# A two-layer graph network: an eighth weight set in the 64-expert layer, and a rearranged stretch ahead of it

### What does this kernel compute?

```python
h = jnp.einsum('nhk,nkf->nhf', weightings, aggregated).reshape(n, D) + conv_bias   # k = 12, 4 of them segment_max
mean = jax.ops.segment_sum(h, batch, num_segments=G) / counts[:, None]              # one graph: mean over all nodes
hc = h - gn_mean_scale * mean[batch]
var = jax.ops.segment_sum(hc * hc, batch, num_segments=G) / counts[:, None]
out = relu(gn_weight * hc * jax.lax.rsqrt(var[batch] + EPS) + gn_bias)
...
x = x + out + mixer_output
xf = _layernorm(x)                                       # 625 x 256
topk_logits, topk_idx = jax.lax.top_k(xf @ Wr + br, 2)   # 64 experts
gates = jax.nn.softmax(topk_logits, axis=1)
for e in range(64):                                      # W1 256x512, W2 512x256, all float32
    y = jax.nn.relu(xf @ W1[e] + b1[e]) @ W2[e] + b2[e]
    out = out + combine[:, e:e + 1] * y
```

### Which lines change?

The ring gets an eighth set, made of the memory of `ya` with `yb` and of `xn` with `weights`; its first half is asked for when `xn` is turned-ready (`norm_ready` 11), its second when `xn` has been stored. In the graph part VectorE only multiplies the four parts; TensorE adds them to `ya` by products with the identity, and ScalarE copies the sum back. ScalarE squares. The norm, its turning and the router's product are done in two groups, tiles 0 to 2 and 3 to 4. Some small VectorE operations after the router are merged, dropped, or moved behind the placing. Cut to its core (semaphore bookkeeping left out):

```diff
-        xn = sb("xn", [TP, NT, D])
+        xn_weights = sb("xn_weights", [128, NT * D + NT * NH * NK + N + 1])
+        xn = xn_weights[0:TP, 0:NT * D].rearrange("p (t d) -> p t d", t=NT)
+        weights = xn_weights[:, NT * D:]
...
-        ya = sb("ya", [TP, NT, D])
-        yb_all = sb("yb", [128, NT, D])
+        yab = sb("yab", [128, 2 * NT * D])
+        ya = yab[0:TP, 0:NT * D].rearrange("p (t d) -> p t d", t=NT)
+        yb_all = yab[:, NT * D:2 * NT * D].rearrange("p (t d) -> p t d", t=NT)
...
+        ew.append([pair[:, 0:2048].rearrange("p (e n) -> p e n", e=2) for pair in (yab, xn_weights)])
...
+        weighed = [arena[0:TP, at:at + 4 * D] for at in (17408, 18688)]
...
             sp.wait_ge(c_out, 16)
-            for s in range(2, RING):
+            for s in range(2, RING - 1):
                 sp.dma_start(ew[s][0], w1v[s]).then_inc(ew1_loaded[s], 16)
-                if s < RING - 1:
+                if s < RING - 2:
                     sp.dma_start(ew[s][1], w2v[s]).then_inc(ew2_loaded[s], 16)
+            sp.wait_ge(norm_ready, 11)
+            sp.dma_start(ew[RING - 1][0], w1v[RING - 1]).then_inc(ew1_loaded[RING - 1], 16)
             sp.wait_ge(xn_stored, 64)
+            sp.dma_start(ew[RING - 1][1], w2v[RING - 1]).then_inc(ew2_loaded[RING - 1], 16)
             sp.wait_ge(spots_out, 4)
-            sp.dma_start(ew[RING - 1][1], w2v[RING - 1]).then_inc(ew2_loaded[RING - 1], 16)
+            sp.dma_start(ew[RING - 2][1], w2v[RING - 2]).then_inc(ew2_loaded[RING - 2], 16)
...
+            def column_sums(t):
+                return pe.matmul(ps[:, 2, 0:D], ones[0:TP, :], ya[:, t, :], start=(t == 0), stop=(t == NT - 1))
+
+            def weighted_sum(t):
+                pe.wait_ge(mx_out, t + 1)
+                if t >= 2:
+                    pe.wait_ge(c_out, 12 + t - 2)
+                pe.matmul(ps[0:TP, 6 + t % 2, 0:D], ident[0:TP, 0:TP], ya[:, t, :], start=True, stop=False)
+                for k in range(4):
+                    m = pe.matmul(ps[0:TP, 6 + t % 2, 0:D], ident[0:TP, 0:TP],
+                                  weighed[t % 2][:, k * D:(k + 1) * D], start=False, stop=(k == 3))
+                m.then_inc(mx_mm, 1)
...
+                for t in range(NT + 1):
+                    if t < NT:
+                        weighted_sum(t)
+                    if t:
+                        pe.wait_ge(c_out, 12 + t - 1)
+                        m = column_sums(t - 1)
+                cproduct(m)
...
             for t in range(NT):
-                pe.wait_ge(c_out, 12 + t)
-                m = pe.matmul(ps[:, 2, 0:D], ones[0:TP, :], ya[:, t, :], start=(t == 0), stop=(t == NT - 1))
-                if t < NT - 1:
-                    keep_running(6, 5)
-            cproduct(m)
-            for t in range(NT):
-                pe.wait_ge(c_out, 17 + t)
+                pe.wait_ge(l_exp, KD + 1 + t)
                 m = pe.matmul(ps[:, 3, 0:D], ones[0:TP, :], yb[:, t, :], start=(t == 0), stop=(t == NT - 1))
             cproduct(m)
             pe.wait_ge(c_out, 21)
-            keep_running(44, 5)
-            pe.wait_ge(c_out, 22)
-
-            turn(xn, norm_ready, 10)
-            keep_running(4, 5)
+            keep_running(36, 5)
+            for g, (t0, t1) in enumerate(HALVES):
+                pe.wait_ge(norm_ready, 10 + g)
+                for j in range(KD):
+                    for t in range(t0, t1):
+                        m = pe.transpose(ps[:, 3 * g + j, (t - t0) * TP:(t - t0 + 1) * TP],
+                                         xn[:, t, j * 128:(j + 1) * 128], ident[0:TP, 0:TP])
+                m.then_inc(tr_mm, 1)
+                if g == 0:
+                    keep_running(12, 5)
+            turns["halves"] = ntr[0]
+            ntr[0] += 1
             turned()
-            router(E1, wr1, xnT)
+            route_tiles(E1, wr1, xnT, 0, HALVES[0][1])
+            ntr[0] += 2
+            turned()
+            m = route_tiles(E1, wr1, xnT, *HALVES[1])
+            m.then_inc(r_mm, 1)
+            moe["r"] += 1
...
+                    act.wait_ge(mx_mm, t + 1)
+                    nc.scalar.copy(ya[:, t, :], ps[0:TP, 6 + t % 2, 0:D]).then_inc(c_out, 1)
                 act.nop()
+            for t in range(NT):
+                act.wait_ge(c_out, 17 + t)
+                nc.scalar.activation(yb[:, t, :], ya[:, t, :], ACT.Square).then_inc(l_exp, 1)
             sqrt_of(gmean[:, :], gmean[:, :], 13)
-            sqrt_of(rstd[:, :], rstd[:, :], 14)
-            act.wait_ge(norm_ready, 10)
+            for g, (t0, t1) in enumerate(HALVES):
+                sqrt_of(rstd[:, t0:t1], rstd[:, t0:t1], 14 + g)
+                act.wait_ge(tr_mm, turns["halves"] + g + 1)
+                if g == 0:
+                    nc.scalar.copy(xnT[:, :, 0:t1 * TP], ps[:, 0:2, 0:t1 * TP]).then_inc(tr_copied, 1)
+                else:
+                    nc.scalar.copy(xnT[:, 1, t0 * TP:N], ps[:, 4, 0:(t1 - t0) * TP]).then_inc(tr_copied, 1)
...
+            def block_ends(nb):
+                mark(v.tensor_scalar(step128[:, 0:nb], iota_f[0:TP, 0:nb], 128.0, 128.0, ALU.mult, ALU.add))
+
             def place(nb, count, held_by=None):
                 each = spot_f.unsqueeze(2).to_broadcast([TP, 2 * NT, nb])
                 cols = spot_col[:, :, 0:nb]
-                done(v.tensor_scalar(step128[:, 0:nb], iota_f[0:TP, 0:nb], 128.0, None, ALU.mult))
                 done(tt(cols, each, step128[:, 0:nb].unsqueeze(1).to_broadcast([TP, 2 * NT, nb]), ALU.is_ge))
                 done(v.tensor_reduce(spot_blk, cols, AX.X, ALU.add))
-                done(v.tensor_scalar(spot_blk, spot_blk, -1.0, None, ALU.add))
...
-                    weigh_largest(t)
+                    if t >= 2:
+                        dve.wait_ge(mx_mm, t - 1)
+                    tt(weighed[t % 2].rearrange("p (k h f) -> p k h f", k=4, h=NH), *largest_factors(t), ALU.mult
+                       ).then_inc(mx_out, 1)
+                dve.sem_inc(dchain, 3 * NT)
+                step.n += 3 * NT
                 dve.nop()
 
             dve.wait_ge(c_mm, 11)
             done(v.scalar_tensor_tensor(out=gmean[:, :], in0=ps[:, 2, 0:D], scalar=1.0 / N,
                                         in1=row("gnms", 128), op0=ALU.mult, op1=ALU.mult))
-            everywhere = gmean[0:TP, :].unsqueeze(1).to_broadcast([TP, NT, D])
             dve.wait_ge(btab_stored, 16 * NT)
             for t in range(NT):
-                done(tt(ya[:, t, :], ya[:, t, :], gmean[0:TP, :], ALU.subtract))
-                tt(yb[:, t, :], ya[:, t, :], ya[:, t, :], ALU.mult).then_inc(c_out, 1)
+                tt(ya[:, t, :], ya[:, t, :], gmean[0:TP, :], ALU.subtract).then_inc(c_out, 1)
+            dve.wait_ge(c_out, 21)
             dve.wait_ge(c_mm, 12)
             done(v.tensor_scalar(gmean[:, :], ps[:, 3, 0:D], 1.0 / N, EPS, ALU.mult, ALU.add))
             v.reciprocal(gmean[:, :], gmean[:, :]).then_inc(var_ready, 1)
             nsq[0] += 1
             dve.wait_ge(rstd_ready, nsq[0])
             done(tt(gmean[:, :], gmean[:, :], row("gnw", 128), ALU.mult))
-            done(tt(ya[:, :, :], ya[:, :, :], everywhere, ALU.mult))
-            done(tt(ya[:, :, :], ya[:, :, :], row("gnb").unsqueeze(1).to_broadcast([TP, NT, D]), ALU.add))
-            v.scalar_tensor_tensor(out=x[:, :, :], in0=ya[:, :, :], scalar=0.0, in1=x[:, :, :], op0=ALU.max,
-                                   op1=ALU.add).then_inc(c_out, 1)
-            dve.wait_ge(c_out, 22)
-
-            layernorm(xn, x)
-            turn(xnT)
+            def group_scale(t0, t1):
+                done(tt(ya[:, t0:t1, :], ya[:, t0:t1, :], gmean[0:TP, :].unsqueeze(1).to_broadcast([TP, t1 - t0, D]),
+                        ALU.mult))
+
+            def group_add(t0, t1):
+                done(tt(ya[:, t0:t1, :], ya[:, t0:t1, :], row("gnb").unsqueeze(1).to_broadcast([TP, t1 - t0, D]),
+                        ALU.add))
+                done(v.scalar_tensor_tensor(out=x[:, t0:t1, :], in0=ya[:, t0:t1, :], scalar=0.0, in1=x[:, t0:t1, :],
+                                            op0=ALU.max, op1=ALU.add))
+
+            def group_spread(t0, t1):
+                for t in range(t0, t1):
+                    mark(v.bn_stats(stats[:, t, :], x[:, t, :]))
+                step.wait()
+                for t in range(t0, t1):
+                    mark(v.bn_aggr(mv[:, t, :], stats[:, t, :]))
+                step.wait()
+                done(v.tensor_scalar(rstd[:, t0:t1], mv[:, t0:t1, 1:2].rearrange("p t o -> p (t o)"), EPS, None,
+                                     ALU.add))
+                v.reciprocal(rstd[:, t0:t1], rstd[:, t0:t1]).then_inc(var_ready, 1)
+                nsq[0] += 1
+
+            def group_norm(t0, t1):
+                dve.wait_ge(rstd_ready, nsq[0])
+                for t in range(t0, t1):
+                    m = v.tensor_scalar(xn[:, t, :], x[:, t, :], mv[:, t, 0:1], rstd[:, t:t + 1],
+                                        ALU.subtract, ALU.mult)
```

(61 more changed lines are left out.)

### What does the profiler show before the change?

The page is one execution under the profiler, slowest core; times in us unless marked ns, Lnnn a source line. Parts: engine busy times, 40 slices in busy tenths (PEclk is TensorE's granted clock), DMA queues, the critical chain, the costliest instruction groups (busy, mean ns, idle before and its releaser), DMA issues.

```text
span 889.6 us, 13820 instructions
## 1 busy us (share of the span) xinstructions
PE 725.7 (82%) x5097; PEld 518.4 (58%) x5097; DVE 464.4 (52%) x1104; ACT 166.7 (19%) x371; POOL 224.8 (25%) x237
## 2 busy tenths in 40 slices
PE   2466887998999858999987888766868899998882
PEld 1354586887898637999944656533424355554441
DVE  7435878847558472311135366698487633332223
ACT  0310231322400012333310022111100022221110
POOL 4000000000000000433301777777010234443210
PEclk9997979999999966999999899988988999999995
DMA  3350110000000045899826456565329399999962
GB/s 106 94 174 1 36 60 1 1 1 1 1 2 2 1 166 177 276 326 312 269 96 241 111 150 174 153 188 162 97 84 371 114 310 403 403 403 402 404 260 88
DMA packets 82273, 147.32 MB, mean 166 GB/s; under 512 B 10413, under 2 KB 54989, under 8 KB 82195
## 3 DMA queue, kind: packets, MB, share of 16 engines
q1 hardware_dynamic: 67622, 115.08, 36.2%
q0 software_dynamic: 11408, 28.34, 11.0%
q10 hardware_dynamic: 3165, 2.88, 0.9%
HBM read 128.25 MB, written 21.47 MB: 168 GB/s over the span
## 4 chain that ended last, share of the span: by engine, by line
PE 56%; DVE 19%; DMA 9%; issue 3%; SPq 2%; POOL 1%; ACT 1%; DVEq 1%; POOLq 0%; ACTq 0%
PE ps L1249 6%; PE ps L1263 5%; PE ps L1046 5%; PE ps L1542 5%; PE ps L1410 5%; PE ps L1565 4%; PE ps L1073 4%; PE ps L901 4%; DVE arena L1819 3%; DVE arena L2609 3%; DMA rows<-in_L_ffn_W_dram 2%; DMA arena<-in_L_ffn_W_dram 2%; PE ps L1019 2%; PE ps L1075 2%; DVE ya L1819 2%
## 5 line engine op out<-in xcount | busy, mean ns | idle before, releaser
L739 POOL DMA_INDIRECT big<-xn_rows,spots x46 | 45.4, 987 | 405.1 <-DVE spots L2234 372.0
L1073 PE MATMUL ps<-big 125*128 125x144 bf16 x825 | 90.6, 237 | 12.7 <-issue 6.5
L1819 DVE TENSOR_TENSOR arena<-arena,ps 125x400 f32 x110 | 58.0, 527 | 79.3 <-PE ps L1075 66.4
L1073 PEld LDWEIGHTS ps<-big 125*128 125x128 bf16 x825 | 81.6, 104 | 17.9 <-DVE big L1819 8.7
L1075 PE MATMUL ps<-big 125*128 125x64 bf16 x825 | 88.5, 201 | 1.8 <-issue 1.8
L1075 PEld LDWEIGHTS ps<-big 125*128 125x128 bf16 x825 | 79.7, 103 | 7.8 <-issue 4.9
L1819 DVE TENSOR_TENSOR big<-ps,b1cols 128x512 f32<-128x512 f32 x32 | 22.1, 692 | 108.3 <-PE ps L1551 108.3
L2609 DVE TENSOR_TENSOR_SCAN arena<-arena,ps 128x512 f32<-128x512 bf16 (+1 forms) x41 | 51.6, 1259 | 40.3 <-PE ps L1428 31.3
L1410 PE MATMUL ps<-arena,kept 125*128 125x512 bf16 (+1 forms) x225 | 56.3, 410 | 17.4 <-DVE arena L2609 16.1
L857 PE MATMUL ps<-zerob 128*128 128x512 bf16 x267 | 68.5, 412 | 0.9 <-DVE big L2365 0.9
L803 POOL DMA_INDIRECT mixw<-btab,srcs x56 | 55.4, 990 | 48.0 <-DMA btab<-yb 31.2
(11 more groups left out here) (393 smaller groups left out, 1191.4 us busy)
## 6 DMA issues: line engine op xcount, KB each, us to landing
arena<-in_L_ffn_W_dram SPq DMA_DIRECT2D x64, 1024.0 KB, 13.3
arena<-in_L_ffn_W_dram POOLq DMA_DIRECT2D x12, 1024.0 KB, 6.7
rtab<-arena SPq DMA_DIRECT2D x40, 256.0 KB, 3.6
arena<-new_node SPq DMA_DIRECT2D x40, 128.0 KB, 3.1
rows<-in_L_ffn_W_dram SPq DMA_DIRECT2D x4, 1024.0 KB
mixw<-in_L_ffn_W_dram SPq DMA_DIRECT2D x4, 1024.0 KB, 20.9
turned<-in_L_ffn_W_dram SPq DMA_DIRECT2D x4, 1024.0 KB, 19.7
kept<-in_L_ffn_W_dram SPq DMA_DIRECT2D x4, 1024.0 KB, 19.9
```

The source lines that it names most:

```text
L1073: pe.matmul(psflat[:, at:at + K2 * WIN], ohs[:, s, u, t * TP:t * TP + 128], pieces[:, 0:K2 * WIN], start=first and t % 2 == 0, stop=False, ...
L1819: return v.tensor_tensor(out, p, q, op)
```

### What were the times without the change?

| | |
|---|---|
| time, median of 3 (lowest to highest) | 893.28 us (889.51 to 894.78) |
| the profiled execution: its time, its span | 891.35 us, 889.6 us |
| DVE finishes the last tile of `ya` | 661.7 us |
| sum over the nodes done, first step of the norm | 662.5 us |
| squares summed | 668.4 us |
| scale, add, add x of all tiles (1.49 us each) | 671.6 to 676.1 us |
| `xn` written, router's logits start on DVE | 680.8 us, 686.4 us |
| first gather of expert rows issued | 703.5 us |
| first expert product | 709.1 us |
| weight transfers end (busy share falls from 1.03) | about 858.5 us |
| a pair of experts on TensorE, unhindered (777.08 to 781.59) | 4.5 us |
| a pair from about 810 to 822 us | 5.9 us |
| last expert product ends | 867.7 us |

### Faster or slower?

New time over old: 0.9934, so faster.

The changed kernel takes 886.88 us (median of 5, 884.38 to 888.61) against 891.88 us before (median of 5, 889.51 to 894.78): a ratio of 0.9934 with a 95% interval of 0.9905 to 0.9963. It is faster, by 5.0 us. The profiled execution has a span of 884.6 us against 889.6 us.

What follows compares the result with a forecast made beforehand. The weight stream at 403 GB/s was taken to bound the expert layer's end, by its bytes and its beginning. 5.2 us from the eighth set and 6.0 us ahead of the loop, 11.2 us off 893.3, gave 882.1 us; range 877 to 888.

Steps and rivals of the forecast that it cites:

- What bounds the loop, and what the eighth set gives there: Expert loop: bound by its weight stream at 403 GB/s; 2.1 MB brought earlier makes that stream 5.2 us shorter.
- It costs nothing there: From 686 to 700 us, ahead of the loop: DMA only 0.28 busy, so loading the eighth set costs nothing.
- The stretch up to the places: From the tile sums through norm, router and small operations: shorter by 6.0 us in sum.
- the tile sums: Graph part: adding on TensorE takes 2.6 us a tile against 3.15 before, with a copy behind; gain about 1.3 us.
- the squares on ScalarE: Norm: five squares of 0.42 us leave VectorE, a last square and its wait come in; gain about 1.7 us.
- the two groups with turning and router: Norm to router: four of ten transposes, half the copies, two fifths of the router's 2.40 us stay behind; 2.2 us net.
- what follows the router: Small operations merged and moved: gain 0.8 us.
- All work from the last tiles' sums to the first gather is one chain, and the loop's stream shifts with it: Ahead of the expert loop: the 6.0 us saved there would make the loop's stream begin earlier.
- its strongest way to a slower kernel: Lower TensorE clock, and xn's store queued behind the eighth set's first half: costs 12 to 15 us, about 896 us; 0.03 slower.
- The lower clock: Ahead of the loop, as a risk: TensorE's new float32 products and fillers take twice as long before every tile and group.
- the 6.0 us of the front: Stretch ahead of the first gather: 1.3 us sums, 1.7 squares, 2.2 groups, 0.8 small operations, all reaching the loop's beginning.

### Why was the prediction right in direction and too large?

It forecast 882.1 us, 11.2 us less than the 893.3 us of the page before. Measured side by side were 891.9 us before and 886.9 us after, 5.0 us less. The time lies in the range of 877 to 888 us; the gain is under half of the one forecast.

**What bounds the loop, and what the eighth set gives there: right.** The forecast was that the expert loop is bound by its weight stream at 403 GB/s and that one set of 2.1 MB less in it is worth 5.2 us. This is the main cause of the measured gain. In the two profiled executions the stretch from the loop's second weight request to the end took 172.07 us before and 166.28 us after. Two kernels that differ by that set alone, both with the requests from set 5 on held back until `xn` was stored, took 886.99 us with seven sets and 882.77 us with eight, and this stretch was 170.79 and 166.56 us in them. One thing stays open: the set added by itself to the kernel before gave 889.2 us, a ratio of 0.9988 (0.9967 to 1.001), with a trace that shows 5.6 us less behind the second request and five of twelve timed runs that were above 890 us.

**"It costs nothing there": this step failed.** The load of the eighth set was put at nothing because the DMA engines were only 0.28 busy from 686 to 700 us. That share was for the most part the store of `xn`: alone it ran at 121 GB/s and a share of 0.34 until about 698 us. The set's first half was asked for at 679.51 us, ahead of the store, and its second half at 700.21 us, beside the first gathers. With everything changed but the eighth set the kernel took 887.65 us (ratio 0.9962 against the changed kernel's 0.9934), and its trace asked for the loop's second transfer 3.0 us sooner. So the set gave 5.0 us in the loop and cost about 3.0 us ahead of it.

**The stretch up to the places: right.** It runs to the moment at which the nodes' places in the experts' lists are known, and the forecast was 6.0 us less. Measured were 7.5 us: 1.49 us in the tile sums (forecast 1.3), and 6.02 us from their end to the places. Of the latter, the squares on ScalarE gave 1.97 us (from the first step of the norm to the sum of squares read: 662.52 to 668.41 us before, 662.10 to 666.02 us after; forecast 1.7), the two groups with turning and router 1.61 us (668.41 to 686.36 against 666.02 to 682.36; forecast 2.2), and what follows the router 2.43 us (686.36 to 702.60 against 682.36 to 696.17; forecast 0.8). The groups gave less because not two fifths but all of the router's products came behind the last turning (2.30 us from 680.02 us). What follows the router gave more by TensorE's clock, which no term of the sum had: 24 products of zeros in front of a real one took 7.03 us before, at a granted clock of 0.57, and 5.34 us after, at 1.00. That is 1.7 of the 2.43 us, and by it the total came out above the 6.0 us.

**"All work from the last tiles' sums to the first gather is one chain, and the loop's stream shifts with it": this step failed.** Two chains end in the first gather: that of the places, and the store of the normalized `xn` to memory, from which the gather reads. Before, the store was in by 698 us and the places known at 702.6 us, so the second chain couldn't be seen in the waits. The change shortened the first chain and lengthened the second, by a 1,024 KB transfer in front of it. In the changed kernel the places were written at 696.17 us, the store was in at 700.18 us (680.53 plus 19.65), and the gather was issued at 700.45 us. The prediction had named this very queue as part of its strongest way to a slower kernel, and had given it no place in the likeliest sum. What was lost, from the marks in the timelines, is 7.2 us:

| | before | after | lost |
|---|---|---|---|
| places to first gather (waits for the store) | 0.95 us | 4.28 us | 3.3 us |
| first gather to first expert product (comes with two weight transfers) | 6.74 us | 8.91 us | 2.2 us |
| first product to the second weight request (product at the lower clock) | 7.24 us | 8.96 us | 1.7 us |

That the store is the cause of the first line was shown by a kernel that asks for six weight transfers only when the store is in or later, where the changed kernel does so with two: the store took 12.3 us, the gather was issued 0.96 us after the places, and the time was 882.77 us (ratio 0.991 to the kernel before). A kernel that only put the eighth set's load behind the store got its gather 2.24 us sooner and no less time: 886.1 us (ratio 0.9939 against the changed kernel's 0.9934). It lost 0.6 us of them between gather and first product (9.54 us, three weight transfers beside it) and 2.0 us behind it, where two expert products instead of one ran at the lower clock. That the weight transfers are what lengthens the second line is read from the traces and not isolated: the stretch was 6.36 and 6.74 us in the two kernels with one transfer under way beside the gathers, and 7.43 to 9.54 us in the six with more.

**The lower clock: looked for in the wrong place.** The prediction priced TensorE's lower clock as a risk of the new products and fillers (products of zeros that keep TensorE running) ahead of the places; there the granted clock was 1.00 (646 to 700 us). It fell where nothing had been edited: the 18 products of zeros that bridge the way to the first rows end at 700.2 us, the rows came at 707.2 us, and the first expert product took 3.65 us instead of 1.94. With 50 such products instead of 18 it took 1.94 us, and the second request came 1.55 us sooner; the timed runs (885.77 us, ratio 0.9951) can't show what that is worth. The kernel with the change but seven sets lost more to it: the first products of its first two pairs took 3.70 and 3.06 us, so that a first product 5.3 us sooner than before brought the second request only 1.8 us sooner.

Put together, by the two profiled executions: 5.8 us less in the loop behind its second request, 0.3 us less ahead of it (7.5 us saved, 7.2 us lost), and 1.1 us more in the unchanged part (its last mark at 646.88 us against 645.80 us), which is the 5.0 us between the spans. The term that failed is the 6.0 us of the front, of which 0.3 us arrived.

### What carries over to other kernels?

Before a chain is shortened, list everything that its last instruction waits for, with the time at which each was ready; the second latest is the cap on what can be gained, and here it lay only 4.6 us ahead (698 against 702.6 us). A small store that was asked for behind a burst of loads moved only when they were done, so count it from the end of the burst, and ask what a new load in the burst does to it. Before a stretch in which the DMA engines are little busy is taken as free, look at what is moving in it and who waits for that. Bridging work of a fixed length (fillers that keep the clock up) has to be measured again when what it bridges moves.

### What did the runs show of the hardware?

- A store of 1.28 MB from 125 partitions ran at 117 to 124 GB/s and a DMA share of 0.34 to 0.36 with nothing beside it, where weight loads into 128 partitions ran at 403 GB/s. The Trainium skill, "DMA: Bandwidth & Descriptors", in the section "Why a DMA increments its semaphore by 16 and not by 1", says that a transfer is spread over the largest number of engines up to 16 that divides its slowest dimensions; of 125 that is 5. The trace agrees: 5 of 16 is 0.31, and 121 of 403 GB/s is 0.30.
- With weights in another queue the same store moved 0.12 MB in 8 us (680 to 688 us of the changed kernel), against 3.18 MB of weights, and 1.16 MB in the 12 us after.
- In the changed kernel TensorE was idle from 700.2 to 707.2 us; the granted clock was 0.76 on average from 700 to 705 us and 0.50, the lower level of 1.2 GHz, from 705 to 710 us. With the expert products running from 709.4 us on it was 0.72 from 710 to 715 us and 1.00, the level of 2.4 GHz, from 715 us on. The Trainium skill, "TensorE: Matmul & The Clock Gate", Part 1, says the same: throttled is the default, and activity releases it. The trace agrees.
- One part of the gain behind the router was the clock itself. Twenty-four products of zeros stand there in front of a real one. They took 7.03 us before, at a granted clock of 0.57 from 686 to 690 us, and 5.34 us in the changed kernel, at 1.00; the weights of the real product were loaded 2.36 us after its input was ready before (692.81 less 690.45) and 0.67 us after it in the changed kernel (687.12 less 686.45). With the eighth set alone, where this code is the same as before, they took 5.34 us too, but the dip lay earlier: the clock was 0.50 from 684 to 686 us, and the router's products took 2.74 us instead of 2.40. In all six kernels with the rearranged stretch they took 5.34 us, at 1.00 from 680 to 695 us. Ahead of the turning TensorE was idle for 2.56 us in the kernel before and 3.03 us with the eighth set alone, and in the changed kernel for 2.05 and 0.36 us ahead of the two groups; that this is what spared the clock isn't isolated by any run.
